# Attention by query block instead of by head pair, with other work set beside it

### Which function is being tuned?

```python
# X: (8, 2048, 1024) f32; 16 heads of 64; hidden width 3072; gate, up and down weights are int32
def attn(x):
    q, k, v = heads(x @ Wq + bq), heads(x @ Wk + bk), heads(x @ Wv + bv)
    s = where(causal, q @ k.T / sqrt(64), -inf)
    return merge(softmax(s) @ v) @ Wo + bo

def ffn(x):                        # weights scaled by 1/127
    return (silu(x @ wg.T) * (x @ wu.T)) @ wd.T

x = x + layernorm(attn(layernorm(x)))
x = x + layernorm(ffn(layernorm(x)))
```

### Which lines change?

The outer loop of attention is the query block, the inner one the pair. K and V of all pairs stay in memory (V with two columns of ones between the heads of a pair instead of 64). The head normalises 8 tiles, projects Q and K of pairs 0 to 3 for blocks 0 and 1, half of V for 8 tiles and the other half for 4. Beside block 0 stands the rest of that and half of V for block 2, beside blocks 1 and 2 the projections of the block ahead and, up to block 1, further tiles of the first normalisation; the Q and K weights are loaded again for blocks 2 and 3 (24 loads instead of 8). Beside block 3 stand the output projection of tiles 0 to 11, their normalisation and transposes, and 20 of the 96 gate/up steps; the other four output tiles follow between later gate/up steps. Ten gate/up weight tiles are loaded twice (34 loads). The bound that is subtracted in the softmax is worked out for four pairs of a block at once, its square root on GpSimd instead of as Ln and Exp on ScalarE. The shares of fill work in `paced` go by the costs given in `COST`.

```diff
-for _c in range(ND):
-    for _b in range(NB):
+BLOCK_FIRST = []
+for _b in range(NB):
+    BLOCK_FIRST.append(len(UNITS))
+    for _c in range(ND):
         _kts = list(range(4 * _b, 4 * _b + 4)) + list(range(4 * _b))
         for _kt in _kts:
             _off = max(0, 128 * (_kt - 4 * _b))
             if _kt == _kts[0]:
-                GROUP_BEGIN[len(UNITS)] = 4 * _c + _b
+                GROUP_BEGIN[len(UNITS)] = ND * _b + _c
             if _kt == _kts[-1]:
-                GROUP_END[len(UNITS)] = 4 * _c + _b
-            UNITS.append((_c, _b, _kt, _off, 512 - _off))
+                GROUP_END[len(UNITS)] = ND * _b + _c
+            UNITS.append((_b, _c, _kt, _off, 512 - _off))
 NU = len(UNITS)
-PER_PAIR = NU // ND
+BLOCK_FIRST.append(NU)
+G_LAST = {g: u for u, g in GROUP_END.items()}
...
+EARLY = 10
+GU_LOADS = list(range(NHC)) + list(range(EARLY))
+GU_ORDER = [(n, hc, si) for n, hc in enumerate(range(EARLY)) for si in range(2)]
+GU_ORDER += [(n, n, si) for n in range(EARLY, EARLY + 4) for si in range(3)]
+GU_ORDER += [(n, n, 3) for n in range(EARLY, EARLY + 4)]
+GU_ORDER += [(n, n, si) for n in range(EARLY + 4, NHC) for si in range(NB)]
+GU_ORDER += [(NHC + hc, hc, si) for hc in range(EARLY - 4) for si in (2, 3)]
+GU_ORDER += [(NHC + hc, hc, si) for si in (2, 3) for hc in range(EARLY - 4, EARLY)]
...
+COST = {"qk": 0.44, "v": 0.44, "wo": 0.44, "gu": 0.44, "t1": 0.9, "t2": 0.9, "nrm": 0.3, "bnd": 0.2}
...
+def prologue():
+    for j in range(5):
+        if j < 4:
+            yield ("st", j)
+        if j >= 1:
+            yield ("xn", j - 1)
+        if j >= 2:
+            yield ("t1", j - 2)
+    yield from v(0, 0)
+    yield ("t1", 3)
+    yield from v(0, 1)
+    yield from v(0, 2)
+    yield ("st", 4)
+    yield from v(0, 3)
+    yield ("xn", 4)
+    yield ("st", 5)
+    yield from qk(0, 0)[:4]
+    yield ("xn", 5)
+    yield ("st", 6)
+    yield from qk(0, 0)[4:]
+    sq = squares(0, 0)
+    yield from sq[0:2]
+    yield ("t1", 4)
+    yield ("xn", 6)
+    yield ("st", 7)
+    yield ("t1", 5)
+    yield ("xn", 7)
+    yield from qk(0, 1)
+    yield from sq[2:4]
+    yield ("t1", 6)
+    yield ("t1", 7)
+    for j in range(4, 8):
+        yield from v(0, j)
+    yield from qk(1, 0)
+    yield from qk(0, 2)
+    yield from sq[4:6]
+    yield from qk(1, 1)
+    yield from qk(0, 3)
+    yield from sq[6:8]
+    yield from qk(1, 2)
+    yield from norms(0, 0)
+    yield from qk(1, 3)
+    yield ("bnd", 0, 0)
+    for j in range(4):
+        yield from v(1, j)
...
+    units = []
+    for j in range(16):
+        at = len(units)
+        if j < 12:
+            units += [[("wo", j, h, i) for i in range(4)] for h in range(2)]
+        else:
+            units += [gu(j - 12)]
+        end = len(units)
+        if j < 12:
+            add(end, ("lnz", j))
+        if 1 <= j <= 12:
+            add(end, ("lnx", j - 1))
+        if 2 <= j <= 13:
+            add(end, ("sq", j - 2))
+        if 3 <= j <= 14:
+            add(end, ("yn", j - 3))
+            add(end, ("x2l", j + 1))
+        if 4 <= j <= 15:
+            add(end, ("t2", j - 4))
+    units += [gu(n) for n in range(4, 2 * EARLY)]
+    add(0, ("x2l", 2), ("x2l", 3))
+    for n in range(4):
+        add(8 + 4 * n, ("gul", n))
+    for i, e in enumerate(squares(3, 1)):
+        add(i // 2, e)
+    add(5, *norms(3, 1))
+    add(7, ("bnd", 3, 1))
+    return beside(units, side)
+
...
+def paced(events, end):
+
+    total = sum(COST.get(e[0], 0.0) for e in events)
+    done = 0.0
+    out = []
+    for e in events:
+        done += COST.get(e[0], 0.0)
+        out.append((end * done / total, e))
+    return out
...
+    for b in range(NB):
+        todo = []
+        lo, hi = BLOCK_FIRST[b], BLOCK_FIRST[b + 1]
+        mid = (lo + hi) // 2
+        spans = [(lo, mid, 0), (mid, hi, 1)] if b < 3 else [(lo, hi, 0)]
+        for first, last, half in spans:
+            todo = paced(fill_of(b, half), 0.97)
+            total = sum(0.2 + 0.00126 * UNITS[u][4] for u in range(first, last))
+            done = 0.0
+            for u in range(first, last, 2):
+                done += sum(0.2 + 0.00126 * UNITS[k][4] for k in (u, u + 1))
+                yield ("score", u)
+                yield ("score", u + 1)
...
+                if u >= 4:
+                    yield ("av", u - 4)
+                    yield ("av", u - 3)
...
+                while todo and todo[0][0] <= done / total + 1e-9:
+                    yield todo.pop(0)[1]
...
+def post():
+
+    n = 2 * EARLY
+
+    def step(k):
+        return gu(n + k)
+
+    yield ("post",)
+    yield from step(0)
+    yield ("recip", NG - 1)
+    yield from step(1)
+    yield from step(2)
+    yield ("scale", NG - 1)
+    yield from step(3)
+    for i in range(8):
+        j = 12 + i
+        if j < NJ:
+            yield from wo(j)
+        if 1 <= i <= 4:
+            yield ("lnx", j - 1)
+        if 2 <= i <= 5:
+            yield ("sq", j - 2)
+        if 3 <= i <= 6:
+            yield ("yn", j - 3)
+        if 4 <= i <= 7:
+            yield ("t2", j - 4)
+        yield from step(4 + i)
+    for k in range(n + 12, len(GU_ORDER)):
+        yield from gu(k)
+
...
-    for name, size in (("v", 49152), ("q", 32768), ("k", 8192), ("wqk", 12288), ("xt", 32768),
-                       ("wv", 8192), ("xn", 4096), ("p", 8192), ("oab", 12288), ("r", 4096), ("q2", 8192),
-                       ("xs", 16384), ("bv", 4096), ("bo", 4096), ("cst", 1280),
-                       ("stg", 2048), ("junk", 2048), ("small", 2496)):
+    for name, size in (("q", 32768), ("k", 32768), ("v", 33280), ("p", 12288), ("oab", 12288), ("r", 4096),
+                       ("wv", 16384), ("xt", 16384), ("wqk", 12288), ("xn", 4096), ("xs", 16384),
+                       ("q2", 8192), ("bv", 4096), ("cst", 1088), ("small", 2048)):
...
+                if u in GROUP_BEGIN and c % 4 == 0:
+                    act.wait_ge(m_nb, 2 * b + c // 4 + 1)
                 src = two(2 * (u % 2)).rearrange("p (i n) -> p i n", i=2)[:, :, 0:w]
                 dst = p_at(u).rearrange("p (i n) -> p i n", i=2)[:, :, 0:w]
-                act.activation(dst, src, AF.Exp, bias=nB[:, c:c + 1], scale=QSCALE).then_inc(m_ex, 1)
+                act.activation(dst, src, AF.Exp, bias=nB[:, ND * b + c:ND * b + c + 1],
+                               scale=QSCALE).then_inc(m_ex, 1)
...
+        wv_load(0)
         wqk_load(0)
+        wqk_load(1)
+        wqk_load(2)
+        wv_load(1)
...
+            elif ev[0] == "cell":
+
+                b, quad = ev[1:]
+                h = 2 * b + quad
+                g.wait_ge(m_nx, max(NRM_NO[b, quad, "q"], NRM_NO[b, quad, "k"]))
+                step(g.tensor_tensor(rt[:, 0:1], qn[:, h:h + 1], km[:, h:h + 1], ALU.mult))
+                step(g.tensor_tensor(rt[:, 1:2], rt[:, 0:1], half_, ALU.pow))
+                if h >= 2:
+                    g.wait_ge(m_bp, h - 1)
+                g.tensor_scalar(bndb[:, 4 * (h % 2):4 * (h % 2) + 4], PICK, rt[:, 1:2], None,
+                                ALU.mult).then_inc(m_bc, 1)
+            elif ev[0] == "qk" and ev[1] == "k" and ev[4] == 3 and ev[2] >= 1:
+                b, c = ev[2:4]
+                ld = wqk_load_of(b, c)
+                if ld + 3 < 3 * ND:
+                    g.wait_ge(m_qp, QK_NO["k", b, c])
+                    wqk_load(ld + 3)
```

More of the change, by code:

```diff
@@ L20 @@
 NHC = FF // 128
+NG = NB * ND
 EPS = 1e-5
@@ L92, in attention_walk @@
-def attention_walk():
-    due = {}
[L95 to L123, removed]
+    return UNITS[u][2] >= 4 * UNITS[u][0]
@@ new lines, with qk, v, squares @@
+GU_END = {}
+SI_END = {}
+for _n, (_ld, _hc, _si) in enumerate(GU_ORDER):
+    GU_END[_ld] = _n + 1
+    SI_END[_si] = _n + 1
+FIRST_TWO = max(SI_END[0], SI_END[1])
+def qk(b, c):
+    return [("qk", w, b, c, i) for w in "qk" for i in range(4)]
+def v(half, j):
+    return [("v", half, j, i) for i in range(4)]
+def squares(b, quad):
+    return [("sqr", b, quad, w, i) for i in range(4) for w in "qk"]
+def norms(b, quad):
+    return [("nrm", b, quad, "q"), ("nrm", b, quad, "k"), ("cell", b, quad)]
@@ new lines, in wo, with gu @@
+def wo(j):
+    return [("wo", j, h, i) for h in range(2) for i in range(4)] + [("lnz", j)]
+def gu(n):
+    return [("gu", n, i) for i in range(8)]
+COST = {"qk": 0.44, "v": 0.44, "wo": 0.44, "gu": 0.44, "t1": 0.9, "t2": 0.9, "nrm": 0.3, "bnd": 0.2}
[44 more added lines that the diff above has]
+        yield from v(1, j)
@@ new lines, in beside, with halves_of, fill_of, add @@
+def beside(units, side):
+    out = []
+    for n, u in enumerate(units):
+        out += side.get(n, []) + u
+    for n in sorted(side):
+        if n >= len(units):
+            out += side[n]
+    return out
+def halves_of(b, c):
+    return [qk(b, c)[:4], qk(b, c)[4:]]
+def fill_of(b, half):
+    side = {}
+    def add(n, *events):
+        side.setdefault(n, []).extend(events)
+    if (b, half) == (0, 0):
+        order = [(0, 4), (1, 4), (0, 5), (1, 5), (0, 6), (0, 7), (1, 6), (1, 7)]
```

(336 more changed lines are left out.)

713 lines of the change are left out of this document (191 added, 522 removed).

### What did one profiled run look like?

One profiled execution on the slowest core, in us unless ns is written; L12 is line 12 of the kernel. 1 busy time (PEld: TensorE's weight loads), 2 busy tenths in 40 slices (PEclk: granted clock), 3 DMA queues, 4 the chain that ended last, 5 costly groups with the idle time before them and its releaser, 6 DMA issues.

```text
span 1058.3 us, 16241 instructions; the slowest of 8 cores (1050.7 to 1058.3 us)
## 1 busy us (share of the span) xinstructions
PE 980.0 (93%) x4952; PEld 420.3 (40%) x4952; DVE 381.2 (36%) x713; ACT 485.1 (46%) x586; POOL 206.2 (19%) x401
## 2 busy tenths in 40 slices
PE   2898999999988989788899999999999999999996
PEld 1443333333333333233444444444444444444442
DVE  1634444444453444356566121221221212222222
ACT  2665777777788788976555311111111111010111
POOL 2562111111111112205544200000000000111110
PEclk9999999999999999999899999999999999999999
DMA  8615101010132111511932443333333220223321
GB/s 213 211 20 92 41 22 42 22 42 22 42 62 42 32 31 33 170 32 25 248 127 81 77 93 60 60 60 60 60 60 50 42 38 1 100 88 111 105 95 60
DMA packets 35057, 76.06 MB, mean 72 GB/s; under 512 B 12768, under 2 KB 12896, under 8 KB 34720
## 3 DMA queue, kind: packets, MB, share of 16 engines
q0 software_dynamic: 11728, 35.66, 17.7%
q1 hardware_dynamic: 22816, 39.20, 11.2%
q10 hardware_dynamic: 432, 0.17, 0.1%
HBM read 87.33 MB, written 14.94 MB: 97 GB/s over the span
## 4 chain that ended last, share of the span: by engine, by line
PE 80%; issue 6%; ACT 6%; DVE 3%; DMA 3%; POOL 2%; ACTq 0%; POOLq 0%; DVEq 0%; SPq 0%
PE ps L678 16%; PE ps L654 15%; PE ps L661 15%; PE ps L595 10%; PE ps L476 8%; PE ps L575 6%; PE ps L632 5%; ACT s_p L738 5%; PE ps L464 4%; DMA s_wv<-wv 2%; DVE s_small L800 1%; PE ps L516 1%; DMA s_x<-x 1%; POOL s_small L973 0%; DVE s_v L815 0%
## 5 line engine op out<-in xcount | busy, mean ns | idle before, releaser
L738 ACT ACTIVATE s_p<-ps,s_small 128x1024 bf16<-128x1024 f32 (+1 forms) x320 | 295.9, 985 | 80.6 <-PE ps L575 78.4
L654 PE MATMUL ps<-s_xt,s_gu 128*128 128x512 bf16 x768 | 181.4, 379 | 2.7 <-ACT s_stg L780 2.7
L661 PE MATMUL ps<-s_xt,s_gu 128*128 128x512 bf16 x768 | 181.4, 379 | 0.0
L780 ACT ACTIVATE s_stg<-ps 128x512 bf16<-128x512 f32 x96 | 57.1, 595 | 240.7 <-PE ps L654 240.7
L678 PE MATMUL ps<-s_wd,s_h 128*128 128x512 bf16 x768 | 165.9, 379 | 0.0
L950 DVE TENSOR_TENSOR s_h<-s_stg,ps 128x512 bf16<-128x512 bf16 x96 | 66.1, 688 | 262.0 <-PE ps L661 238.5
L595 PE MATMUL ps<-s_p,s_v 128*128 128x512 bf16 (+3 forms) x640 | 145.1, 349 | 4.3 <-DVE s_oab L900 2.1
L476 PE MATMUL ps<-s_xt,s_wqk 128*128 128x512 bf16 x512 | 128.3, 379 | 0.0
L575 PE MATMUL ps<-s_q,s_k 64*128 64x512 bf16 (+3 forms) x640 | 96.0, 349 | 23.8 <-ACT s_p L738 23.0
L654 PEld LDWEIGHTS ps<-s_xt,s_gu 128*128 128x128 bf16 x768 | 75.0, 98 | 92.9 <-issue 3.2
L678 PEld LDWEIGHTS ps<-s_wd,s_h 128*128 128x128 bf16 x768 | 75.1, 98 | 90.6
(11 more groups left out here) (77 smaller groups left out, 699.5 us busy)
## 6 DMA issues: line engine op xcount, KB each, us to landing
s_gu<-wgu POOLq DMA_DIRECT2D x24, 512.0 KB, 5.1
s_xs<-x SPq DMA_DIRECT2D x16, 512.0 KB, 4.1
s_r<-inv SPq DMA_DIRECT2D x64, 128.0 KB, 2.8
y<-s_xs SPq DMA_DIRECT2D x16, 512.0 KB, 2.9
s_x<-x SPq DMA_DIRECT2D x12, 512.0 KB, 9.6
s_wd<-wd POOLq DMA_DIRECT2D x24, 256.0 KB, 5.9
s_wqk<-wqk POOLq DMA_DIRECT2D x8, 512.0 KB, 5.6
s_xb<-x POOLq DMA_DIRECT2D x8, 512.0 KB, 8.3
```

The source lines that it names most:

```text
L654: m = pe.matmul(bank(bg), s_gu[:, 2048 * (hc % 4) + 128 * kc: 2048 * (hc % 4) + 128 * (kc + 1)], xt(si, kc, 0, 512), start=(kc == 0), stop ...
L661: m = pe.matmul(bank(bg + 1), s_gu[:, 2048 * (hc % 4) + 1024 + 128 * kc: 2048 * (hc % 4) + 1024 + 128 * (kc + 1)], xt(si, kc, 0, 512), sta ...
L738: act.activation(dst, src, AF.Exp, bias=nB[:, c:c + 1], scale=QSCALE).then_inc(m_ex, 1)
L780: act.activation(s_stg[:, 512 * (k % 2):512 * (k % 2 + 1)], bank(bg), AF.Silu, bias=0.0, scale=1.0 / 127.0).then_inc(m_si, 1)
```

### What were the times without the change?

| what | value |
|---|---|
| median of 3 runs (lowest to highest) | 1058.6 us (1056.9 to 1061.52) |
| profiled execution: its time, span of its slowest core | 1059.9 us, 1058.3 us |
| TensorE matmuls busy | 980.0 us, 93% of the span |
| ScalarE / VectorE / GpSimd busy | 485.1 / 381.2 / 206.2 us |
| exp of a unit, all widths | 320, mean 985 ns, 295.9 us in all |
| first and last score matmul start at | 85.7 us, 483.7 us |
| first Silu starts at | 522.1 us |
| Q/K, gate and up weight loads | 8 of 512 KB and 24 of 512 KB, landing 5.6 and 5.1 us after issue |
| mean DMA rate | 72 GB/s |

### What happened to the run time?

The edit cost 6.8% of the run time.

The changed kernel takes 1130.8 us (median of 4, 1128.8 to 1131.1) against 1057.9 us: 1.068 of the time before, 95% interval 1.065 to 1.071. It is slower by 73 us, where 1062 us was forecast, with 1092 us as the upper end.

The account below looks back on a forecast made before the run. TensorE was taken to bound the kernel (980 of 1058 us busy), with ScalarE limiting block 3. Start 79, blocks to 601, then 279, 166 and 10 gave 1056; 6 more for delayed exps gave 1062 us, range 1030 to 1092.

Parts of the forecast that it names:

- about 254 us for 208 us of matmuls: Block 3: two table loads per Silu, about 40 or 51 us in all, make ScalarE, 94% busy, the limit.
- the sum: Whole kernel: attention starts at 79, blocks take 68, 86, 114 and 254, then 279, 166 and 10: 1056 us.
- The head: Before attention: starting after half of the tiles' normalisation and 224 projection matmuls (48 us) saves 6 us; attention starts at 79.
- 12 us of waits for exps: Blocks 1 and 2: ScalarE about 75 of 80 and 101 of 108 us against TensorE, so waits of some 12 us stay.
- The remaining work: Behind block 3: 76 gate/up steps and four output tiles 279 us, down projection 166, tail 10.
- The rival of 1025 us: Block 3: table switches hide in ScalarE's waits and TensorE's pace holds, about 1025 us; no own chance, faster overall 0.37.

### Why was the prediction wrong?

**The main cause of the slowdown was forecast, and nearly at its size.** The largest part of the 73 us, 30 us, is the switching of ScalarE's tables. The changed kernel puts 20 Silus between the exps of block 3 (the last query block, with gate/up steps beside it), and each costs two loads of 1.28 us; the profile shows 41 loads, 52.6 us, where there was one. ScalarE is busy 224 of 250 us there, and TensorE waited 25.1 us for exps. With Identity in place of these Silus the kernel took 1100.5 instead of 1130.8 us, and block 3 took 217 instead of 251 us. The prediction compared both engines step by step and gave block 3 about 254 us for 208 us of matmuls. That 254 came so near to 251 is in part luck: ScalarE 94% busy for 254 us would be 239 us of work, and it had 225 us, 90% of its time, beside 217 us of matmuls. So the delay over the matmuls was put at 46 us, where the block without the switches is 34 us shorter. Only 30 of the 52.6 us reach the end; ScalarE has slack of its own in that stage (173 of 217 us busy without the switches). On the price of a load, the Trainium skill, ScalarE: Activation LUTs, "What ACT_TABLE_LOAD costs", states 1283 ns and a drain of some 1380 ns on top. The 1283 ns agree; the drain does not appear: two exps that started at 556.87 us and lasted 2.14 us are followed by a load at 559.03 and the Silu at 560.33.

**The step that failed is the sum's treatment of everything outside block 3.** It weighed TensorE against ScalarE and gave no term to VectorE, GpSimd and the order of loads. The head, blocks 0 to 2 and what follows block 3 were put at 79, 268 and 455 us and took 89, 310 and 477: 74 us more.

In blocks 0 to 2 the forecast was 256 us of matmuls and 12 us of waits for exps. Measured were 267 us of matmuls, part of them at a lower granted clock (0.96 over the stretch), and 44 us of idle TensorE, of which 6 us were waits for exps, 19 for the copies of attention's output, 6 for a mask and 6 for the copies of V. Behind these copies and masks stands VectorE, which is late for two reasons.

- *GpSimd's squares hold VectorE.* GpSimd squares Q and K for the bound of the softmax. Before, a square ran when a projection came out, one at a time but for the first five. In the new order GpSimd's list also holds weight loads for which it waits on TensorE, and five rows of four to eight squares start right behind such a load (the eight at 130.68 us behind a wait of 3.9 us, the eight at 328.62 us behind one of 9.4 us). Masks and scalings on VectorE (a scaling multiplies the output by the inverse denominator) then can wait for the whole row: two masks took 8.75 us instead of 0.48, and ended behind the eighth square. The matmuls by V wait for the mask or for the copy of the output behind it. With each square held back to its place in the list the kernel took 1115.5 us, with the squares on VectorE 1118.1 us, gains of 16 and 14 us; in the second the masks' mean is 286 ns instead of 437 and the scalings' 684 instead of 915. The Trainium skill, SBUF — State Buffer, "Who interferes with whom", says that a VectorE `tensor_tensor` with both inputs in SBUF contends with a GpSimd operation that reads SBUF, over an exclusive lock. The trace agrees for masks and scalings; the copies of Q and K, which read their data from PSUM, take 746 to 750 ns with the squares on GpSimd or on VectorE. But the squares are only a part: with them held back, blocks 0 to 2 still took 299 us, with 33 us of idle TensorE.
- *VectorE waits for the denominators.* The sums of the softmax and their inverses go through memory. In the changed kernel VectorE stood 31.8 us for them (21.9 and 9.9), 11.6 us before. That the inverse is due sooner where the short groups of a block follow each other is argued, not tested. The trace shows the wait reach TensorE, 10.8 us in one wait of the kernel with the squares on VectorE. With the squares held back, blocks 0 to 2 still took 31 us more than forecast; how much of that is due to the denominators stays open.

**Behind block 3 a term was missing too.** The remaining work was put at 455 us and took 477. Sixteen loads of down weights issued at once delayed the gate/up weights behind them (25.4 us from issue to landing), TensorE stood 18.4 us, and the granted clock was 0.92 over the 110 us around it. With the same loads issued two per four steps the kernel took 1111.3 us, 19.5 us less, at a clock of 1.00, and the gate/up weights landed after 7.4 us. The forecast had no term for these loads. Their number was not the trouble, but that a row of early loads went out at once ahead of urgent ones.

**The head was misjudged.** Attention was to start 6 us earlier after only half of the normalisation. It started at 89.0 instead of 85.7 us, with the waits for normalised tiles up from 20.0 to 29.5 us. Weights for several pairs and the other half of V are now loaded in that same stretch, 3.67 MB in the first 45 us instead of 1.57, and the rows land later: the statistics of the sixth tile start at 40.59 us behind a wait of 4.9 us for its load, before at 30.27 us without a wait. Whether those weights are the reason was not tried.

**The rival of 1025 us was out of reach.** It said that the switches would hide. They do not, and without them, with the loads spread and the squares paced, the kernel takes 1064.8 us, 1.006 of the time before. The new order does take away waits for exps, 9.2 us in that kernel instead of 23.0. But TensorE waits 11.5 us for output copies (2.1 before), 9.5 for V's copies (5.2) and 29.2 for the first tiles (20.0):

```profile
PE ps L651 <- ACT s_xn L844: 29.2, 6, 14.6
PE ps L684 <- DVE s_oab L967: 11.5, 7, 4.2
PE ps L710 <- DVE s_v L942: 9.5, 4, 5.7
PE ps L666 <- ACT s_p L830: 9.2, 22, 0.6
```

These are TensorE's longest waits in the kernel with all three edits; they tell where the rest stands, and no run separates them further.

### What carries over to other kernels?

When work is moved beside a stage that another engine limits, list which functions that engine will alternate between: a Silu of 0.6 us between exps cost ScalarE 3.2 us. Then ask of every helper engine what it will do when its inputs lie ready early: it runs ahead, in rows, and a row of two-input operations on GpSimd can stop VectorE's for as long as it lasts, just as a row of early loads delays the urgent ones behind it. Tying the helper's work to the progress of the engine that sets the end won 16 us for the squares and 19.5 us for the loads.

### What did the runs show of the hardware that was not expected?

An operation of VectorE that meets a row of GpSimd operations need not get its turn between two of them: two masks, 0.48 us elsewhere, waited through eight squares of 1.03 us, 8.75 us in all. It is not always so. At the end of another row two scalings and a square shared the delay, the scalings with 2.78 us instead of 1.4, the square with 1.48 instead of 1.04:

```profile
185.12 2.78 DVE L977 TENSOR_TENSOR s_q<-s_oab,s_r 64x512 bf16<-64x512 f32 x2 [3.99 <-DMA s_r<-inv]
185.87 1.48 POOL L1081 TENSOR_TENSOR s_q<-s_k 128x512 bf16<-128x512 bf16 x1
```

What decides between the two was not tried. And a switch of ScalarE's table costs its 1.28 us and next to nothing more: 0.02 us lie between the end of the load and the Silu.
